# Attention and int8 layer on one core: a quarter of the last batch's probability sums on TensorE, the layer's weight prepared with ScalarE and PSUM, and a new order of the small pieces

## What was changed

In the last batch GpSimd leaves out the fourth key tile's additions of the first three groups, 12 in all, and TensorE's product with ones takes the sum of three key tiles and then the fourth tile itself as a second addend (12 more small products). ScalarE's exponential of a fourth key tile there waits for these sums in place of GpSimd's additions. The four residual products of the last batch stand apart from the final part of the output projection (`last_residual`), amid the other pieces and before their tile's end, and the pieces get a new order; the sums of the last group's first three key tiles move into unit 63. The last batch's bias addition writes a buffer of its own, so it waits for the first norm and no longer for the rounding, and it moves from step 21 to step 11 of the tail. In the first batch the weight is rounded by ScalarE in SBUF, transposed, clipped by VectorE in PSUM and then converted by ScalarE, where VectorE did both the rounding and the clipping in SBUF ahead of the transpose; the diagonal scales move from VectorE to ScalarE. Nearly all unit numbers of the three tables change by a few units (cut here to some lines of each).

```diff
@@ -42,96 +42,96 @@
 FIRST_BY_HEAD = (0, 1, 2)
 FIRST_LEAD = 24
 FIRST_Q1_PASSES, FIRST_Q2_PASSES = (range(0, 7), range(7, 12)), (range(0, 6), range(6, 12))
-FIRST_V_PE = (2, 3, 4)
-FIRST_AT = dict(v_act=4, vt_pe=6, vt_act=5, max_pe=0, max_act=0, max_dve=0, stack_act=5)
+FIRST_V_PE = (2, 4, 5)
+FIRST_AT = dict(v_act=5, vt_pe=6, vt_act=6, max_pe=0, max_act=0, max_dve=0, stack_act=4)
 FIRST_T_AHEAD = 8
 
 W_HI_X_HI, W_HI_X_LO, W_LO_X_HI = 0, 1, 2
 FIRST_PASS_ORDER = {K: (W_HI_X_HI, W_LO_X_HI, W_HI_X_LO), Q0: (W_HI_X_HI, W_HI_X_LO, W_LO_X_HI),
                     Q1: (W_HI_X_HI, W_HI_X_LO, W_LO_X_HI)}
 WARM = (5, 3, 2)
-PV_AT = (15, 19, 23, 23, 28, 31, 39, 39, 47, 51, 54, 55, 61, 63, 72, 72)
+PV_AT = (15, 19, 23, 23, 28, 28, 39, 39, 48, 50, 54, 55, 62, 63, 72, 72)
 
 
...
 MIDDLE = dict(
...
-    sums_pe=(5, 19, 38, 53),
-    inv_act=(7, 20, 39, 53),
-    scale_dve=(8, 23, 41, 55),
-    wo_pe=((9, 12, 16), (18, 20, 21, 22), (32, 34), (41, 42, 43)),
-    bias_pool=(27, 39, 44, 53),
+    sums_pe=(5, 19, 37, 53),
+    inv_act=(7, 18, 37, 53),
+    scale_dve=(8, 23, 39, 55),
+    wo_pe=((10, 12, 16), (18, 19, 20, 21), (33, 34), (39, 41, 43)),
+    bias_pool=(31, 36, 43, 54),
...
 FIRST = dict(
...
-    sums_pe=(16, 21, 38, 53),
-    inv_act=(20, 22, 37, 53),
-    scale_dve=(3, 23, 39, 55),
+    sums_pe=(17, 21, 38, 52),
+    inv_act=(15, 21, 38, 53),
+    scale_dve=(8, 24, 41, 55),
...
 LAST = dict(
...
-    sums_pe=(6, 19, 38, 56),
-    inv_act=(6, 21, 38, 56),
-    scale_dve=(8, 23, 40, 56),
-    wo_pe=((0, 8, 9, 12), (21, 25), (31, 33, 35, 37), (40, 42)),
-    bias_pool=(25, 36, 53, 56),
+    sums_pe=(7, 17, 37, 53),
+    inv_act=(7, 21, 38, 54),
+    scale_dve=(8, 23, 38, 53),
+    wo_pe=((3, 4, 10, 13), (15, 21), (31, 32, 33, 35), (42, 47)),
+    bias_pool=(27, 39, 50, 51),
...
 def plan_of(front, tail):
@@ -140,19 +140,23 @@
 
 
 
-WO_HI_ACT = (1, 2, 5, 8)
-WEIGHT_DVE = (7, 17, 36, 41)
-WEIGHT_T_PE = (12, 26, 41, 43)
-WEIGHT_LOAD_SP = (0, 3, 23, 42)
-DIAGONAL_DVE, SPREAD_SCALES = 44, 48
-
-LAST_WO_PE = (45, 58, 63)
-
-
-
-LAST_STEPS = dict(res1=0, rstd1=2, norm1=2, maxx=6, round=6, bias=21, xqt=2, xq=7, ffn=4, rescale=12, res2=14, rstd2=36, norm2=42)
+WO_HI_ACT = (3, 4, 5, 9)
+WEIGHT_DVE = (5, 21, 28, 38)
+WEIGHT_ROUND_ACT = (7, 24, 30, 40)
+WEIGHT_T_PE = (7, 27, 34, 47)
+WEIGHT_CLIP_DVE = (16, 28, 37, 48)
+WEIGHT_INT_ACT = (16, 28, 38, 51)
+WEIGHT_LOAD_SP = (3, 4, 19, 30)
+SPREAD = dict(diagonal=39, spread=54, copy=63)
+
+LAST_WO_PE = ((48, 73, 64), (44, 65, 61), (45, 68, 71), (66, 76, 76))
+LAST_SUMS_PE = 63
+
+
+
+LAST_STEPS = dict(res1=0, rstd1=1, norm1=1, maxx=7, round=5, bias=11, xqt=4, xq=6, ffn=8, rescale=15, res2=16, rstd2=22, norm2=38)
 LAST_TILE = 2
-LAST_PV = {12: 62, 13: 62, 14: 62}
+LAST_PV = {12: 57, 13: 58, 14: 61}
 
 
 def last_tail():
@@ -227,9 +231,9 @@
         y_sb, round_sb, z_sb = (sb(n, [P, D]) for n in ("y_sb", "round_sb", "z_sb"))
         xq_tok = round_sb[:, 0:D // 2].bitcast(BF16)
         xq_sb = sb("xq_sb", [P, KC, P], BF16)
-        tail_sets = [dict(y=y_sb[:], xn=x_tok[:, t, :], z=z_sb[:], xq=xq_sb[:], bank=tail_bank) for t in range(QT)]
+        tail_sets = [dict(y=y_sb[:], xn=x_tok[:, t, :], xb=x_tok[:, t, :], z=z_sb[:], xq=xq_sb[:], bank=tail_bank) for t in range(QT)]
         last_sets = [dict(sum=(front_bank, s_bank[:, 0, :], s_bank[:, 1, :], tail_bank)[t], y=x_tok[:, t, :],
-                          xn=probs[:, 0, t, :], z=probs[:, 1, t, :],
+                          xn=probs[:, 0, t, :], xb=probs[:, 2, t, :], z=probs[:, 1, t, :],
                           xq=probs[:, 3, t, 0:D // 2].bitcast(BF16).rearrange("p (c t) -> p c t", c=KC),
                           bank=(st_bank[:, 0, :], st_bank[:, 1, :], o_bank, z_bank)[t]) for t in range(QT)]
 
@@ -333,6 +337,10 @@
                 for j in heads:
                     eng.wait_ge(first_k_stacked[j], STACKED // NKV)
             wait(eng, k_stacked, b * STACKED)
+
+        def adds_before(b, i):
+
+            return (b * GROUPS + i) * ADDS - (NKV * i if is_last(b) else 0)
 
         def before(b, p, i):
 
@@ -499,7 +507,7 @@
                 i = GROUPS - 1
                 if part == 0:
                     wait(pe, o_lo_done, (B - 1) * GROUPS + i)
-                    pe.wait_ge(sum_done, ((B - 1) * GROUPS + i) * ADDS + ADDS - 2 * NKV)
+                    pe.wait_ge(sum_done, adds_before(B - 1, i) + NKV)
                 pe.wait_ge(exp_done, B * UNITS - (0 if part else NKV))
                 for n in ((0, 1) if part == 0 else (2,)):
                     addend = (prob_sum[:], probs[:, QT - 2], probs[:, QT - 1])[n]
@@ -514,10 +522,17 @@
 
                 wait(pe, o_lo_done, b * GROUPS + i)
 
-                pe.wait_ge(sum_done, (b * GROUPS + i + 1) * ADDS)
-                for j in range(NKV):
-                    last = nc.tensor.matmul(z_bank[j * HEAD:(j + 1) * HEAD, :], ones[:, 0:HEAD], prob_sum[:, j, :],
-                                            start=True, stop=True, skip_group_check=True)
+                if is_last(b):
+                    pe.wait_ge(sum_done, adds_before(b, i) + 2 * NKV)
+                    pe.wait_ge(exp_done, b * UNITS + (i + 1) * QT * NKV)
+                    addends = (prob_sum[:], probs[:, QT - 1])
+                else:
+                    pe.wait_ge(sum_done, (b * GROUPS + i + 1) * ADDS)
+                    addends = (prob_sum[:],)
+                for n, addend in enumerate(addends):
+                    for j in range(NKV):
+                        last = nc.tensor.matmul(z_bank[j * HEAD:(j + 1) * HEAD, :], ones[:, 0:HEAD], addend[:, j, :],
+                                                start=(n == 0), stop=(n == len(addends) - 1), skip_group_check=True)
                 last.then_inc(z_done, 1)
 
             def first_max_t(half):
@@ -544,10 +559,11 @@
                 last = passes(bank, lambda g: o_hi[:, slot_of(b, g), tile], lambda g: o_lo[:, slot_of(b, g), tile],
                               lambda g: wo_hi[:, g, :], lambda g: wo_lo[:, g, :], numbers)
                 if numbers.stop == PASSES:
-                    if is_last(b):
-                        pe.wait_ge(x_tok_in[t], B * 16 + 16)
-                        last = nc.tensor.matmul(bank, ident[:], x_tok[:, t, :], start=False, stop=True, skip_group_check=True)
                     last.then_inc(wo_done, 1)
+
+            def last_residual(t):
+                pe.wait_ge(x_tok_in[t], B * 16 + 16)
+                nc.tensor.matmul(last_sets[t]["sum"], ident[:], x_tok[:, t, :], start=False, stop=False, skip_group_check=True)
 
             def take_tail_bank():
 
@@ -573,6 +589,17 @@
                     else:
                         take_tail_bank()
                 out_proj(B - 1, t, last_sets[t]["sum"], range(3 * first, 3 * end))
+
+            def last_pieces(u):
+                for t in range(QT):
+                    if u == LAST_WO_PE[t][0]:
+                        last_out_proj(t, 0, 2)
+                for t in range(QT):
+                    if u == LAST_WO_PE[t][2]:
+                        last_residual(t)
+                for t in range(QT):
+                    if u == LAST_WO_PE[t][1]:
+                        last_out_proj(t, 2, 3)
 
             def xq_transpose(b, t):
                 w = buffers(b, t)
@@ -607,7 +634,7 @@
                 last.then_inc(w_bcast, 1)
 
             def weight_transpose(o):
-                pe.wait_ge(w_clipped, o + 1)
+                pe.wait_ge(w_rounded, o + 1)
                 if o == 0:
                     pe.wait_ge(front_lo, SPLIT_AT[Q2] + 1)
                 wait(pe, w_t_read, o)
@@ -662,9 +689,11 @@
                             out_proj_in_turn(b - 1, t, plan["wo_pe"][t].index(u), len(plan["wo_pe"][t]))
                         if not tail and u == WEIGHT_T_PE[t]:
                             weight_transpose(t)
-                        if not front and t < QT - 1 and u == LAST_WO_PE[t]:
-                            last_out_proj(t, 0, 2)
-                    if not tail and u == SPREAD_SCALES:
+                    if not front:
+                        last_pieces(u)
+                        if u == LAST_SUMS_PE:
+                            last_sums(0)
+                    if not tail and u == SPREAD["spread"]:
                         spread_scales()
 
             pe.wait_ge(consts_set, 2)
@@ -700,12 +729,10 @@
             for b in range(1, B - 1):
                 segment(b, b % 2, front=True, tail=True)
             segment(B - 1, 1, front=False, tail=True)
-            last_sums(0)
             last_sums(1)
             pv(B - 1, 1, STEPS - 1)
-            for t in range(QT - 1):
-                last_out_proj(t, 2, 3)
-            last_out_proj(QT - 1, 0, 3)
+            for u in range(UNITS, UNITS + 16):
+                last_pieces(u)
             for t in range(QT):
                 last_out_proj(t, 3, 4)
             for step, t in last_tail():
@@ -771,7 +798,10 @@
                     else:
 
```

(166 more changed lines are left out.)

## The program it belongs to

```python
# x (8, 512, 512) f32, 8 batches of 512 tokens; 16 query heads of 32, 4 key heads
q = (x @ Wq).reshape(B, S, HQ, HEAD_DIM).transpose(0, 2, 1, 3)
k = (x @ Wk).reshape(B, S, HKV, HEAD_DIM).transpose(0, 2, 1, 3)   # repeated 4 times
v = (x @ Wv).reshape(B, S, HKV, HEAD_DIM).transpose(0, 2, 1, 3)   # repeated 4 times
scores = jnp.einsum('bhqd,bhkd->bhqk', q, k) / jnp.sqrt(HEAD_DIM)
attn = jax.nn.softmax(scores, axis=-1)
out = jnp.einsum('bhqk,bhkd->bhqd', attn, v).transpose(0, 2, 1, 3).reshape(B, S, HQ * HEAD_DIM)
x = layernorm(x + out @ Wo)

w_max = jnp.clip(jnp.max(jnp.abs(weight), axis=1, keepdims=True), 1e-08, None)
w_scale = w_max / 127.0
w_q = jnp.clip(jnp.round(weight / w_scale), -128, 127).astype(jnp.int8)
x_scale = jnp.maximum(jnp.max(jnp.abs(x), axis=2, keepdims=True) / 127.0, 1e-12)
x_q = jnp.clip(jnp.round(x / x_scale), -128, 127).astype(jnp.int8)
y = jnp.einsum('bnd,od->bno', x_q, w_q) * x_scale * w_scale.squeeze(1)[None, None, :] + bias
x = layernorm(x + y)
```

## Where the time went without the edit

| | |
|---|---|
| median of 3 runs | 787.29 us (787.06 to 788.59) |
| the profiled execution, own time | 784.89 us |
| its span, first to last instruction | 783.1 us |
| mean granted TensorE clock | 0.989 |
| TensorE busy (matmul) | 738.4 us, 94% of the span |
| VectorE busy | 612.2 us, 78% |
| GpSimd busy | 600.9 us, 77% |
| ScalarE busy | 480.0 us, 61% |

### Profiler output for the unedited kernel

How to read it: one execution, slowest core, us unless ns; L and a number is a source line. 1 busy time by engine, 2 the same in 40 slices (tenths; PEclk the granted TensorE clock), 3 DMA queues, 4 the chain that set the end, 5 groups by cost and what they waited for, 6 DMA issues and landing times.

```text
span 783.1 us, 12359 instructions
## 1 busy us (share of the span) xinstructions
PE 738.4 (94%) x3705; PEld 429.3 (55%) x3733; DVE 612.2 (78%) x1075; ACT 480.0 (61%) x873; POOL 600.9 (77%) x698
## 2 busy tenths in 40 slices
PE   8988979999999999999999999999999999999993
PEld 7554544656456654566546663566545664544451
DVE  3777878778987798877888789877987778779546
ACT  4254646656765676656766567655766667666835
POOL 6466748785987789875987869966998859888845
PEclk9999999999999999999999999999999999999998
DMA  7441312233332423323332332323332333022211
GB/s 227 121 138 28 82 42 83 69 95 88 89 94 58 109 76 102 84 62 98 86 99 65 95 96 69 109 55 95 86 106 69 84 93 92 31 57 57 66 41 54
DMA packets 56577, 65.58 MB, mean 84 GB/s; under 512 B 25664, under 2 KB 27712, under 8 KB 56512
## 3 DMA queue, kind: packets, MB, share of 16 engines
q1 hardware_dynamic: 55664, 62.68, 29.5%
q0 software_dynamic: 784, 2.10, 1.0%
q10 hardware_dynamic: 64, 0.02, 0.0%
HBM read 20.71 MB, written 8.39 MB: 37 GB/s over the span
## 4 chain that ended last, share of the span: by engine, by line
PE 49%; POOL 21%; issue 10%; DVE 6%; ACT 6%; SPq 3%; POOLq 3%; DMA 1%; ACTq 0%; DVEq 0%
POOL prob_sum L1180 18%; PE front_bank L387 9%; PE s_bank L437 8%; PE oz_bank L493 8%; PE st_bank L474 8%; PE tail_bank L387 8%; SPq L354 3%; ACT probs L776 2%; PE oz_bank L519 2%; POOLq L1196 2%; POOL x_tok L1205 2%; DVE row_max L965 2%; PE front_bank L394 1%; PE tail_bank L596 1%; POOLq L1194 1%
## 5 line engine op out<-in xcount | busy, mean ns | idle before, releaser
L776 ACT ACTIVATE probs<-st_bank 128x512 f32<-128x512 f32 x512 | 296.0, 594 | 179.6 <-PE st_bank L474 173.4
L965 DVE TENSOR_REDUCE row_max<-s_bank 128x1 f32<-128x512 f32 x480 | 317.0, 680 | 54.5 <-PE s_bank L437 52.7
L1180 POOL TENSOR_TENSOR prob_sum<-prob_sum,probs 128x512 f32<-128x512 f32 x248 | 311.0, 1287 | 5.2 <-ACT probs L776 5.1
L1180 POOL TENSOR_TENSOR prob_sum<-probs 128x512 f32<-128x512 f32 x128 | 161.4, 1285 | 77.7 <-PE oz_bank L519 52.6
L437 PE MATMUL s_bank<-k_stack,q_stack 96*128 96x512 f32 x480 | 212.9, 443 | 8.3 <-DVE row_max L965 7.6
L474 PE MATMUL st_bank<-q_stack,k_stack 98*128 98x512 f32 x512 | 207.4, 407 | 3.3 <-ACT probs L776 2.0
L437 PEld LDWEIGHTS s_bank<-k_stack,q_stack 96*128 96x128 f32 x480 | 90.4, 188 | 125.0 <-issue 69.7
L493 PE MATMUL oz_bank<-probs,v_tok 128*32 128x512 f32 x1024 | 132.0, 605 | 0.8 <-issue 0.3
L474 PEld LDWEIGHTS st_bank<-q_stack,k_stack 98*128 98x128 f32 x512 | 97.3, 191 | 31.6 <-ACT probs L776 13.1
L493 PEld LDWEIGHTS oz_bank<-probs,v_tok 128*32 128x32 f32 x1024 | 23.1, 108 | 53.0 <-issue 46.3
L1192 POOL TENSOR_TENSOR rs<-mv,small 128x1 f32<-128x1 f32 x64 | 12.3, 192 | 50.3 <-DVE mv L1022 50.3
(11 more groups left out here) (189 smaller groups left out, 1022.1 us busy)
## 6 DMA issues: line engine op xcount, KB each, us to landing
q_stack<-q_parts SPq DMA_DIRECT2D x348, 64.0 KB, 2.0
x_tok<-in_L_attn_x SPq DMA_DIRECT2D x36, 256.0 KB, 2.9
y_sb<-in_L_attn_x SPq DMA_DIRECT2D x28, 256.0 KB, 2.8
out<-z_sb SPq DMA_DIRECT2D x28, 256.0 KB, 2.3
k_stack<-k_parts SPq DMA_DIRECT2D x84, 64.0 KB, 2.0
q_stack<-o_lo SPq DMA_DIRECT2D x24, 64.0 KB, 2.0
probs<-in_L_attn_Wq SPq DMA_DIRECT2D x1, 1024.0 KB, 7.3
prob_sum<-in_L_attn_Wo POOLq DMA_DIRECT2D x4, 256.0 KB, 4.1
```

Of the source, the lines that this page charges most:

```text
L776: nc.scalar.activation(probs[:, kt, j, :], st_bank[:, j % 2, :], ACT.Exp, scale=SCALE).then_inc(exp_done, 1)
L965: nc.vector.tensor_reduce(row_max[:, i % 2, j * QT + qt:j * QT + qt + 1], s_bank[:, qt % 2, :], AX_X, ALU.max).then_inc(max_done, 1)
L1180: nc.gpsimd.tensor_tensor(prob_sum[:, j, :], first, probs[:, kt, j, :], ALU.add).then_inc(sum_done, 1)
```

## Forecast, written ahead of the run

TensorE was taken to bound the middle batches, with GpSimd at times holding it up in the last. Last batch 1.4, residual products 1, bias additions 1 and first batch 0.5 made about 4 us: 783.6 us, range 779.5 to 788.

## Measured

The edit saved 1.3% of the run time.

| | before | after |
|---|---|---|
| median of 4 runs each | 787.94 us (787.06 to 788.72) | 777.21 us (776.84 to 780.39) |
| the profiled execution, own time | 784.89 us | 780.39 us |
| its span | 783.1 us | 778.5 us |
| mean granted TensorE clock | 0.989 | 0.985 |

The ratio is 0.9873, 95% interval 0.9844 to 0.9902: 10.7 us (1.3%) faster, outside the range forecast. Measured once more, among the experiments, it was 0.988 (0.984 to 0.992), with a profiled execution of 775.13 us.

The account below looks back on a forecast made before the run.

Parts of the forecast that it names:

- The first batch was priced at 0.5 us: First batch: VectorE loses eight weight passes for four in PSUM, ScalarE has room, TensorE idles 2.3 of 20 us; 0.5 us won.
- The last batch was priced at 1.4 us won: Last batch: 12 additions leave GpSimd; 3 us of TensorE's idle time goes, 1.4 us net of the new products.
- GpSimd is nearly full, so it is what TensorE waits for: Last batch: GpSimd busy 17.0 of 20 us, TensorE idle 1.5 of 20, at times waiting for GpSimd.
- The new products were also undersized: Last batch: TensorE gets 12 new products of 0.14 us, 1.6 us in all.
- The tail was priced at 2 us won: Tail: 1 us from residual products leaving the final stretch, about 1 us from earlier bias additions.
- the bias additions: Tail: three, 3.73 us, ran late and rescaled tiles waited for them; run earlier they give about 1 us.
- the rival that the prediction named: Tail: residuals overrun the wait, delaying the first norm 2 to 3 us; with middle batches 2 us slower, 790 us; slower 0.13.
- The middle batches were priced at 0, within 2 us: Middle batches: TensorE busy 98 of 100 us, so shifted unit numbers count 0, within 2 us either way.

## Looking back

### Why the prediction was right in its direction and wrong in its size

The prediction was 783.6 us, 4 us faster, with a range from 779.5 us; measured were 777.21 us. The main cause of the measured 10.7 us is the weight's preparation in the first batch, some 6 us. With that alone moved (ScalarE rounds, VectorE clips in PSUM after the transpose, ScalarE makes the diagonal scales), at the old places, the kernel took 780.55 us beside 786.89 (0.9923, interval 0.9898 to 0.9949), and with all of the first batch's changes taken out of the change 783.94 us beside 777.83. The rest came with the new tables of the middle batches, once another part was changed too. The direction was luck: of the 3.9 us that the prediction added up, 3.4 were for the last batch and the tail, which gave nothing, and the gain lies where it counted 0.5 and 0. (From 787.3 us its terms lead to 783.4 us, not quite 783.6.)

**The first batch was priced at 0.5 us and is worth 6.** The price went by the shares of a stretch: ScalarE has room, TensorE's idle time is 2.3 of 20 us. What failed was to take those shares for the price and not to look at the instructions that the change removes. VectorE's roundings, clips and diagonal scales took 13.0 us in the profile of before (6.2 + 2.7 + 4.1), and by the shortest of each kind they would have been 4.8 us (4 x 0.486 + 4 x 0.427 + 4 x 0.275): 8.2 us were standing still, each time while GpSimd was adding, once for 3.3 us until the last of its additions in a row was over. VectorE's row maxima stand in order behind them, and TensorE needs those: 5.1 us of waits for them from 30 to 130 us, and 1.3 us for a clipped tile. Where the clip works in PSUM it took 0.68 to 0.69 us each time with GpSimd adding as before, and ScalarE's roundings 0.71 to 0.73 us. So of the 10.2 us by which VectorE was less busy with the weight's path alone changed, 8.2 are the standing still and only 2.0 are work (4.8 less 2.7 for the new clips). No run removed the standing still and left these instructions on VectorE in SBUF; that it is the cause, and not the 2.0 us of work, rests on these times and on TensorE's waits right behind them. The Trainium skill ("SBUF — State Buffer", "Who interferes with whom") says that VectorE shares one pair of SBUF ports with GpSimd, that `tensor_scalar` can use it, and that whichever of the two comes second stands fully still. This trace agrees, with 3.772 us for 0.486, and its clip in PSUM, at 0.69 us, is not among the blocked ones.

**The clock was no term of the sum and belongs in it.** Before, the granted clock fell to its lower level at 66.6 us and at 107.5 us, for 3.4 us each, just behind TensorE's waits of 2.3 and 2.7 us. With the weight's path changed alone it stayed at full speed throughout the first batch's units, and these took 7.6 us less (92.4 for 100.0). Of this, 4.3 us are idle time of TensorE (10.2 to 5.9; the waits behind the weight's work fell by 5.1, some others grew) and 3.3 us are busy time (89.8 to 86.5, for 446 matmuls each). An estimate from the 6.8 us at half the clock is 3.4 us lost, so the clock can account for the busy time. The changed kernel with its new tables doesn't keep the full clock: in the profile of its first measurement the clock was at the lower level for 6.8 us from 54.8 us, behind three waits of TensorE of 1.00, 1.15 and 0.94 us between 49 and 55 us for VectorE's work on the projections, and again for 3.4 us from 126.5 us, behind a wait of 1.94 us; in the second profile for 3.4 us from 56.6 us. In the windows view of the first of them:

```profile
55.00:61.00 6.00, 5.82 (x22) 3.35 (x22) 3.92 (x8) 3.05 (x6) 6.00 (x6) 0.50 0.36 94
```

**The last batch was priced at 1.4 us won, and its part shows no gain.** The step that failed: GpSimd is nearly full, so it is what TensorE waits for. It was busy 66.9 of 76.6 us, and TensorE waited directly for it for 0.3 us in all of them, and for some 0.9 us more at one remove, through ScalarE; the prediction counted on 3 us of TensorE's idle time to go. (It took that idle time as 6 us in 90; its own rate, 1.5 of 20 us, gives 6.7, and the last batch's units had 5.0 in 76.6 us.) The new products were also undersized: 24 matmuls of 0.13 us, 3.1 us, where the prediction counted 12. With the last batch's part alone TensorE's idle time in the units fell by 0.8 us (5.0 to 4.2), its busy time grew by 4.2, and the kernel took 789.34 us, 1.0035 (1.0018 to 1.0053) of before; with only that part undone it took 777.15 us beside 777.83 for the whole. It was carried by the rest.

**The tail was priced at 2 us won and kept its length,** 34.4 us from the start of the last exponential to the end before, 34.5 us after. One of those 2 us was for the bias additions, which were said to run late, with the rescaled tiles waiting for them. That was misread: in the trace of before no instruction waits for a bias addition. GpSimd's first three of them run from 767.22 to 770.95 us, about 1.24 us each, and VectorE reads the first result at 769.66 us, right behind its own preceding instruction, without idle time:

```profile
769.58 0.16 DVE L1040 RECIPROCAL x_scale<-x_scale 128x1 f32<-128x1 f32 x1
769.66 0.69 DVE L1055 TENSOR_TENSOR probs<-st_bank,probs 128x512 f32<-128x512 f32 x1
```

In the rest of the tail three things cancel, by the two profiles. The last group's sums come earlier, and `o_lo`, the low half of the last group's attention output, which the last piece of the output projection needs, is ready 7.5 us after that exponential instead of 9.3 (1.8 us won). But three of the residual products now stand between that exponential and the first statistics of the first norm, where one did, and together with the pieces they outlast the wait for `o_lo`, so these statistics start 3.5 us after `o_lo` is ready instead of 2.0 (1.5 us lost, the rival that the prediction named). And from those to the first tile's second statistics it takes 10.9 us instead of 10.4. In the timeline of the changed kernel:

```profile
747.25 1.12 PE L566 MATMUL front_bank<-x_tok,ident 128*128 128x512 f32 x2
...
751.44 0.79 PE L395 MATMUL front_bank<-wo_hi,o_hi 128*128 128x512 f32 x1
...
752.54 1.02 PE L566 MATMUL tail_bank<-x_tok,ident 128*128 128x512 f32 x2
...
755.00 0.70 DVE L1065 BATCH_NORM_STATS2 stats<-front_bank 128x6 f32<-128x512 f32 x1 [3.52 <-PE front_bank L395]
...
761.26 4.96 POOL L1247 TENSOR_TENSOR probs<-probs,bias 128x512 f32<-128x512 f32 x4
```

The last-but-one piece of the first tile starts at 751.44 us, when `o_lo` is ready at 751.48 us, and another residual product stands behind it, at 752.54. The bias additions start at 761.26 us, 6 us earlier than before, and gain nothing, as nothing waited for them.

**The middle batches were priced at 0, within 2 us, and are worth 1.5 to 5 us.** New tables alone measured 0.9981 (0.9961 to 1.0001); on top of the first batch's part the median went from 781.19 to 777.15 us, and on top of the last batch's with the new places of V from 788.96 to 783.94 us. The five batches behind the second took 452.0 to 453.8 us in the five profiles with the old tables and 448.1 to 449.1 in four of five with the new; the kernel with the new tables alone, at 452.1 us, is the fifth, and why it didn't gain there stays open. That TensorE is busy 98 of 100 us was true and didn't rule the gain out: its idle time over these five batches fell from 11.4 to 9.4 us (452.0 less 440.6, 448.1 less 438.7), and the other half of the 3.9 us is in what the profile counts as busy, for a reason that no run shows. The parts' ratios (0.9939, 1.0035, 0.9981) multiply to 0.9955 against 0.988 of the whole, so some 6 us, with an interval of several us, depend on company. By the profiles two places have a share in them: these five batches, 3 to 4 us shorter in company than with the new tables alone, and the last batch's units, which take 80.0 us with the old places of the products with V and 78.2 us with the new. What in the company does it stays open.
